# Gate and up weights two channels to a partition, identity products in TensorE's waits, three output tiles summed on TensorE

**Profiler page.** How to read it: one execution, slowest core, us unless ns; L and a number is a source line. 1 busy time by engine, 2 the same in 40 slices (tenths; PEclk the granted TensorE clock), 3 DMA queues, 4 the chain that set the end, 5 groups by cost and what they waited for, 6 DMA issues and landing times. The chain is left out here.

```text
span 625.8 us, 10828 instructions
## 1 busy us (share of the span) xinstructions
PE 521.4 (83%) x2656; PEld 401.3 (64%) x2664; DVE 449.9 (72%) x1397; ACT 369.4 (59%) x998; POOL 284.7 (45%) x289
## 2 busy tenths in 40 slices
PE   7887777778999999999989999999813999999500
PEld 5432443445677887778878789998602888888400
DVE  4559986877979788787676585477530888888658
ACT  2898967647969678695655856656411554545200
POOL 1416544534666466664047127107632455556500
PEclk9877798998999999999999999999955999999855
DMA  7225667555533122200982029302294458986295
GB/s 254 78 75 122 193 173 193 153 172 172 174 102 102 32 77 96 101 2 15 304 241 82 11 69 361 118 1 101 100 318 144 131 158 283 295 270 204 104 398 205
DMA packets 88602, 96.74 MB, mean 155 GB/s; under 512 B 7234, under 2 KB 80602, under 8 KB 87530
## 3 DMA queue, kind: packets, MB, share of 16 engines
q1 hardware_dynamic: 77498, 75.66, 40.2%
q0 software_dynamic: 6144, 17.34, 7.5%
q10 hardware_dynamic: 4912, 3.17, 1.9%
HBM read 60.20 MB, written 35.78 MB: 153 GB/s over the span
## 5 line engine op out<-in xcount | busy, mean ns | idle before, releaser
L985 PE MATMUL ps<-big 128*128 128x256 f32 (+6 forms) x1856 | 434.9, 375 | 29.7 <-DVE ps L1496 9.4
L985 PEld LDWEIGHTS ps<-big 128*128 128x128 f32 (+2 forms) x1864 | 300.8, 182 | 114.0 <-DVE ps L1496 24.1
L615 POOL TENSOR_TENSOR big<-big 128x512 f32<-128x512 f32 x64 | 86.9, 1359 | 123.6 <-DVE big L1505 102.5
L650 POOL DMA_INDIRECT dispatched<-big x64 | 62.7, 980 | 75.1 <-DVE big L1714 41.0
L679 POOL DMA_INDIRECT expert_out<-big x64 | 61.4, 960 | 56.9 <-issue 39.6
L862 ACT ACTIVATE big<-big 128x256 f32<-128x256 f32 x128 | 57.9, 502 | 42.4 <-DVE big L1627 42.4
L1616 DVE CUSTOM_DVE_ANT_0 big<-ps,big 128x256 f32<-128x256 f32 x128 | 49.0, 419 | 33.4 <-PE ps L985 31.0
L851 ACT ACTIVATE big<-big 128x256 f32<-128x256 f32 x128 | 63.4, 499 | 1.0 <-DVE big L1616 0.4
L769 ACT ACTIVATE big<-big 128x255 f32<-128x255 f32 x128 | 56.9, 498 | 1.3 <-issue 0.9
L965 ACT ACTIVATE big<-ps 128x256 f32<-128x256 f32 x64 | 24.6, 384 | 42.1 <-PE ps L1361 41.9
L985 PE MATMUL ps<-big,ident 128*128 128x512 f32 x68 | 44.5, 743 | 1.2 <-POOL big L615 0.9
(11 more groups left out here) (208 smaller groups left out, 650.6 us busy)
## 6 DMA issues: line engine op xcount, KB each, us to landing
dispatched<-initrec SPq DMA_DIRECT2D x8, 1092.0 KB, 9.5
big<-dispatched SPq DMA_DIRECT2D x32, 273.0 KB
big<-state_rows SPq DMA_DIRECT2D x16, 512.0 KB, 5.3
expert_out<-zeros SPq DMA_DIRECT2D x8, 1024.0 KB, 8.0
big<-in_L_ffn_w_gate SPq DMA_DIRECT2D x32, 256.0 KB
big<-in_L_ffn_w_up SPq DMA_DIRECT2D x32, 256.0 KB
big<-in_L_ffn_w_down SPq DMA_DIRECT2D x32, 256.0 KB
big<-expert_out SPq DMA_DIRECT2D x3, 2048.0 KB, 14.0
```

The source lines that it names most:

```text
L615: pool.tensor_tensor(place, hst[s % 2], c_row(s), ALU.mult).then_inc(prod_done, 1)
L650: pool.indirect_dma_start(xg_dram, bass.IndirectOffsetOnAxis(loc[:, (2 * b + h) % 4, i:i + 1], 0), rec[:, (2 * b + h) % 4, :], None).then_ ...
L985: mm = lambda o, a, b, s, e, **k: pe.matmul(o, a, b, start=s, stop=e, **k)
```

**Timings so far.**

| what | value |
|---|---|
| time, median of 3 | 625.25 us |
| profiled execution: its own time, its span | 627.51 us, 625.8 us |
| busy share: PE, DVE, ACT, POOL | 83%, 72%, 59%, 45% |
| mean granted TensorE clock (1.00 is 2.4 GHz) | 0.917 |
| TensorE's last work before the experts' turns, but for the 8 position products at 459.81 to 460.92 | 454.34 us |
| granted clock, 455 to 457 us and 457 to 459 us | 0.95, 0.50 |
| median of a 128x128 fp32 weight load (PEld, L1269) | 141 ns |
| load of `expert_out`, 8 MB, issued | 593.78 us |
| its rate, 604 to 608 us | 426 GB/s |
| VectorE's first instruction of the sums | 598.73 us |
| VectorE, one tile: 1024, 512, 256 columns and the residual | 1.22 + 0.69 + 0.43 + 0.48 us |

**Reference program.**

```python
# E = 64 experts, K = 8 of them for a token, C = 128 slots each, D = 256, F = 128
x2 = x.reshape(T, d)                                   # T = 1024 tokens
logits = x2 @ gate_w.T
probs = softmax(logits)
top_w, top_i = top_k(probs, K)
...
loc = flat_e * C + jnp.minimum(pos, C - 1)
xg = zeros((E*C + 1, d)).at[safe_loc].set(x2[tok])[:E*C].reshape(E, C, d)
h = silu(einsum('ecd,edf->ecf', xg, w_gate)) * einsum('ecd,edf->ecf', xg, w_up)
y = einsum('ecf,efd->ecd', h, w_down).reshape(E * C, d)
y_tok = y[loc] * flat_w[:, None]
out = zeros((T, d)).at[tok].add(y_tok)                 # sum of 8 rows for a token
```

**Change tried.** Gate and up weights are loaded with channels 2p and 2p+1 in partition p, which makes one contiguous kilobyte for each expert and matrix of a partition; the turns of xg take every second column to match, and gate and up lie side by side for a whole expert. TensorE gets products of the identity with itself, whose result nobody reads: 22 after the last logits and 70 once the positions have been used. At the end tiles 2, 4 and 6 are summed on TensorE by eight products with the identity into one bank; the order of the tiles changes, tile 7 is loaded in two halves, and VectorE adds each half onto the residual. Three semaphores are merged into others that count the same events.

```diff
 GATE = 2 * NST + 1
 PAIRED = 2 * NST
 LATE = 2 * NST
-SUMS = ((0, 1), (1, 3), (3, 5), (5, 7), (7, 8))
+
+BY_PE = (2, 4, 6)
+ORDER = (0, 1, 3, 2, 5, 4, 7, 6)
+SUMS = ((0, 1), (1, 3), (3, 5), (5, 6), (6, 7))
...
             def step_one(g):
-                act.wait_ge(exp1_done, g + 1)
-                act.activation(l_of(g), z_of(g), ACT.Identity, bias=1.0).then_inc(one_done, 1)
+                act.wait_ge(exp1_done, g + 2)
+                act.activation(l_of(g), z_of(g), ACT.Identity, bias=1.0).then_inc(one_ln_done, 1)
 
             def step_ln(g):
-                act.wait_ge(exp1_done, g + 1)
+                act.wait_ge(exp1_done, g + 2)
                 act.wait_ge(round_done, g + 1)
-                act.activation(l_of(g), z_of(g), ACT.Ln, bias=1.0).then_inc(ln_done, 1)
+                act.activation(l_of(g), z_of(g), ACT.Ln, bias=1.0).then_inc(one_ln_done, 1)
...
-        yk_ld = [sem(f"yk_ld{r}") for r in range(5)]
+        yk_ld = [sem(f"yk_ld{r}") for r in range(7)]
+        load_of = lambda t: yk_ld[next(i for i, (lo, hi) in enumerate(SUMS) if lo <= t < hi)]
...
             def load_experts(e, place, signal):
 
                 dst = big[:, bass.ds(place * SLOTW, 2 * SLOTW)]
-                gu = dst[:, 0:4 * DM].rearrange("p (w g f) -> p w g f", g=2, f=FE)
+                gu = dst[:, 0:4 * DM].rearrange("p (a g w) -> p a g w", g=2, w=ND * FE)
                 for g, w in enumerate((w_gate, w_up)):
-                    sp.dma_start(gu[:, :, g, :], w[bass.ds(e, 2)].rearrange("a (c p) f -> p (a c) f", p=P)
+                    sp.dma_start(gu[:, :, g, :], w[bass.ds(e, 2)].rearrange("a (p c) f -> p a (c f)", c=ND)
                                  ).then_inc(signal, 16)
...
             for i, (lo, hi) in enumerate(SUMS):
                 src = yk_dram[lo * P * TOPK:hi * P * TOPK, :].rearrange("(t p k) d -> p t (k d)", p=P, k=TOPK)
                 sp.dma_start(yall[:, lo:hi, :], src).then_inc(yk_ld[i], 16)
-            for t in range(NT):
-                sp.wait_ge(out_done, t + 1)
+
+            last = yk_dram[(NT - 1) * P * TOPK:NT * P * TOPK, :].rearrange("(p k) d -> p (k d)", k=TOPK)
+            for h in range(2):
+                half = slice(h * TOPK // 2 * DM, (h + 1) * TOPK // 2 * DM)
+                sp.dma_start(yall[:, NT - 1, half], last[:, half]).then_inc(yk_ld[5 + h], 16)
+            for i, t in enumerate(ORDER):
+                sp.wait_ge(out_done, i + 1)
                 b, h = t // 2, t % 2
                 sp.dma_start(out[b, h * P:(h + 1) * P, :], xres[:, t, :]).then_inc(stored, 16)
...
+            def keep_busy(count):
+
+                for _ in range(count):
+                    mm(M7[:, 0:P], ident[:, :], ident[:, :], True, True)
...
                 for h, at in tail_at(k, 0):
                     if at == 2:
                         logits(NB - 1, h)
+                        if h == 1:
+                            keep_busy(22)
...
                 for c in range(ND):
-                    ins = pe.transpose(bank(r % 2)[:, c * P:(c + 1) * P], xg[:, r, c * P:(c + 1) * P], ident[:, :])
+                    ins = pe.transpose(bank(r % 2)[:, c * P:(c + 1) * P], xg[:, r, c:DM:ND], ident[:, :])
                 ins.then_inc(xgT_ps, 1)
...
+                gu = columns(t, r, low, r % 2 * 2 * DM, 2 * DM).rearrange("p (g c f) -> p g c f", g=2, c=ND)
                 for c in range(ND):
-                    ins = mm(bank(2 + r % 2)[:, 0:2 * FE], xgT[:, r % 2, c],
-                             columns(t, r, low, r % 2 * 2 * DM + c * 2 * FE, 2 * FE), c == 0, c == 1)
+                    ins = mm(v2(bank(2 + r % 2)[:, 0:2 * FE], 2), xgT[:, r % 2, c], gu[:, :, c], c == 0, c == 1)
                 ins.then_inc(gu_ps, 1)
 
...
             pe.wait_ge(pos_used, NT)
+            keep_busy(70)
             pe.wait_ge(ld_pre, 24 * (NSLOT + NMORE))
             run_steps(pe, NE, 8, [(0, xg_turn), (1, gate_up), (2, h_turn), (3, down)], cuts=(NSLOT + NMORE,))
+
+            for i, t in enumerate(BY_PE):
+                pe.wait_ge(load_of(t), 16)
+                for r in range(TOPK):
+                    ins = mm(bank(i)[:, 0:DM], ident[:, :], yall[:, t, r * DM:(r + 1) * DM], r == 0, r == TOPK - 1)
+                ins.then_inc(yd_ps, 1)
...
             run_steps(dve, NE, 8, [(1, gated), (2, rows), (3, weigh)])
 
-            for t in range(NT):
-                y = yall[:, t]
-                dve.wait_ge(yk_ld[(t + 1) // 2], 16)
-                link(dve.tensor_tensor(y[:, 0:4 * DM], y[:, 0:4 * DM], y[:, 4 * DM:8 * DM], ALU.add))
+            def four(y):
                 link(dve.tensor_tensor(y[:, 0:2 * DM], y[:, 0:2 * DM], y[:, 2 * DM:4 * DM], ALU.add))
                 link(dve.tensor_tensor(y[:, 0:DM], y[:, 0:DM], y[:, DM:2 * DM], ALU.add))
-                dve.scalar_tensor_tensor(out=xres[:, t, :], in0=y[:, 0:DM], scalar=tg[:, 3:4], in1=xres[:, t, :],
-                                         op0=ALU.mult, op1=ALU.add).then_inc(out_done, 1)
+
+            def onto(t, total):
+                return dve.scalar_tensor_tensor(out=xres[:, t, :], in0=total, scalar=tg[:, 3:4], in1=xres[:, t, :],
+                                                op0=ALU.mult, op1=ALU.add)
+
+            for t in ORDER:
+                y = yall[:, t]
+                if t in BY_PE:
+                    dve.wait_ge(yd_ps, NE + 1 + BY_PE.index(t))
+                    onto(t, bank(BY_PE.index(t))[:, 0:DM]).then_inc(out_done, 1)
+                elif t < NT - 1:
+                    dve.wait_ge(load_of(t), 16)
+                    link(dve.tensor_tensor(y[:, 0:4 * DM], y[:, 0:4 * DM], y[:, 4 * DM:8 * DM], ALU.add))
+                    four(y)
+                    onto(t, y[:, 0:DM]).then_inc(out_done, 1)
+                else:
+                    dve.wait_ge(yk_ld[5], 16)
+                    four(y[:, 0:4 * DM])
+                    link(onto(t, y[:, 0:DM]))
+                    dve.wait_ge(yk_ld[6], 16)
+                    four(y[:, 4 * DM:])
+                    onto(t, y[:, 4 * DM:5 * DM]).then_inc(out_done, 1)
```

More of the change, by code:

```diff
@@ L280, in flamingo_kernel @@
         stacked, rows_st, rows_ld, zero_done = sem("stacked"), sem("rows_st"), [sem("rows_ld0"), sem("rows_ld1")], sem("zero_done")
-        tanh_done, a_exp, a_neg = sem("tanh_done"), sem("a_exp"), sem("a_neg")
+        tanh_done, a_neg = sem("tanh_done"), sem("a_neg")
         ctxT_ps, ctxT_sb, scaled, inT_ps, inT_sb = (sem("ctxT_ps"), sem("ctxT_sb"), sem("scaled"), sem("inT_ps"),
@@ L286, in flamingo_kernel @@
         xdbl_ps, xdbl_sb, rests, mid_sb = sem("xdbl_ps"), sem("xdbl_sb"), sem("rests"), sem("mid_sb")
-        dt_ps, abs_done, exp1_done, ln_done = sem("dt_ps"), sem("abs_done"), sem("exp1_done"), sem("ln_done")
-        one_done, round_done, clamp_done = sem("one_done"), sem("round_done"), sem("clamp_done")
+        dt_ps, abs_done, exp1_done, one_ln_done = sem("dt_ps"), sem("abs_done"), sem("exp1_done"), sem("one_ln_done")
+        round_done, clamp_done = sem("round_done"), sem("clamp_done")
         relu1_done, dt_done, dtu_done = sem("relu1_done"), sem("dt_done"), sem("dtu_done")
@@ L750, in _ @@
             act.activation(tg[:, :], gates[:, :], ACT.Tanh).then_inc(tanh_done, 1)
-            act.activation(aexp, alog, ACT.Exp).then_inc(a_exp, 1)
+            act.activation(aexp, alog, ACT.Exp).then_inc(exp1_done, 1)
             middle(0)
@@ L1458, in step_round @@
             def step_round(g):
-                dve.wait_ge(one_done, g + 1)
+                dve.wait_ge(one_ln_done, 2 * g + 1)
                 link(dve.scalar_tensor_tensor(out=d_of(g), in0=l_of(g), scalar=-1.0, in1=z_of(g), op0=ALU.add, op1=ALU.subtract))
@@ L1463, in step_log @@
             def step_log(g):
-                dve.wait_ge(ln_done, g + 1)
+                dve.wait_ge(one_ln_done, 2 * g + 2)
                 link(dve.tensor_tensor(d_of(g), l_of(g), d_of(g), ALU.subtract))
@@ L1480, in _ @@
             step_round(0)
-            dve.wait_ge(a_exp, 1)
+            dve.wait_ge(exp1_done, 1)
             dve.tensor_scalar(aneg, aexp, -1.0, None, ALU.mult).then_inc(a_neg, 1)
```

**Effect.** New time over old: 0.9957, so close to no change.

The changed kernel takes 621.54 us (median of 7 runs, 619.50 to 623.25), the kernel before 624.13 us in the runs beside them (7 runs, 623.26 to 625.87). The ratio is 0.9957, with a 95% interval of 0.9939 to 0.9976: 2.6 us are gained, with 1.5 to 3.8 us as the interval. The forecast was 619.1 us, a gain of 6.1 us on 625.25.

The account below looks back on a forecast made before the run. TensorE was taken to bound the experts' turns (unchanged), its wait for dispatched rows to lower the clock before them, and VectorE to bound the end: 625.25 - 1.5 (clock) - 4.7 (end) = 619.1 us, range 615.8 to 622.3.

Parts of the forecast that it names:

- the two terms of the sum: Gains subtracted from 625.25 us: 1.5 us from TensorE's clock before the experts' turns, 4.7 us at the kernel's end.
- faster by over 0.5%: Whole kernel: the outcome of a gain above 0.5%, given 0.87, against 0.07 for within 0.5% and 0.06 for slower.
- Larger pieces and strided turns leave the experts' stretch alone: Experts' turns: TensorE is the limit and never waits for weights, so larger loads and every-second-column turns change nothing.
- The forecast's way to the other side: Experts' turns: every-second-column reads at half speed add 28 us over 64 experts, about 647 us; slower by over 0.5%: 0.06.
- The clock gives 2.3 us, less what the 70 products may delay: 1.5 us: Start of the experts: 4.6 us of half-clock work takes 2.3 us less at full clock; 1.5 us counted as gained.
- the estimate for the clock alone: Start of the experts: some 4.6 us of work at half clock would take 2.3 us with the clock kept up.
- The feared delay: TensorE's wait for dispatched rows: the 70 products, 15 to 20 us, end between 3 us early and 2 us late.
- The end gives 4.7 us: Kernel's end: loads complete at about 616 us, TensorE's tile 6 at about 617, VectorE done at 619.0 instead of 623.66.
- The base of the sum: Whole kernel: the starting time of 625.25 us from which the gains of 1.5 and 4.7 us were subtracted.

**Why the prediction was right in direction and range, and too high in the gain.**

The forecast was 619.1 us, 6.1 us gained, range 615.8 to 622.3. Measured were 621.54 us and 2.6 us at first, and 620.64 us and 3.7 us in a second comparison. The direction and the range held; the gain was overrated, and the two terms of the sum were off in opposite directions, so that one miss hid part of the other: by the traces 5.3 us were gained behind the start of the last logits, of 1.5 and 4.7 us forecast, and that these lie so near to each other is in part luck. The gain by the medians is 0.4% at first and 0.65% then; "faster by over 0.5%", which had been given 87%, is thus not met by the first comparison.

The main cause of the measured gain is two things that the traces separate. Identity products in TensorE's wait keep the clock at full speed and shorten the stretch from the last logits to the last expert product from 134.1 to 134.4 us to 130.6 to 131.0 us; taking only the products away brought 133.9 us back. The sums on TensorE shorten the end, from the first load of the experts' rows to VectorE's last instruction, from 29.7 to 29.9 us to 27.7 to 27.9 us; putting only the old end back gave 29.7 us. Together that is some 5.3 us from the logits to the end of the span (171.6 to 172.1 us before, 166.4 to 166.7 us after).

**"Larger pieces and strided turns leave the experts' stretch alone": right.** With only the old layout put back the stretch took 131.2 us. The forecast's way to the other side, a strided turn at half speed at 28 us, did not come: two gate and up products take 0.86 us in both traces. The median with the old layout was 0.9 to 1.8 us below that of the changed kernel, with overlapping intervals, so a small cost elsewhere is not excluded.

**"The clock gives 2.3 us, less what the 70 products may delay: 1.5 us": right mechanism, undersized.** Measured were 3.0 to 3.9 us over both traces of each kernel, 2.9 to 3.4 us against the kernel without the products. From the start of the experts to their last product it is 2.3 us in the first pair of traces, 108.69 against 106.35 us, and 3.0 us in the second, 109.30 against 106.34 us; the estimate for the clock alone was about right. What was missed lies ahead: the position products also ran at half clock before, and they are on the path to the dispatch. From the logits to the finished slots it took 9.33 us before and 8.89 us after. The rest of the way to the first turn scatters: from the logits to that turn it is 25.7 and 24.8 us in the two traces of before, and 24.7 and 24.2 us in those of the change. The feared delay did not come: the 70 products took 15.9 us, 227 ns each, and ended 1.22 us before the rows had landed. The Trainium skill ("TensorE: Matmul & The Clock Gate", Part 1) calls half speed the default state that activity releases; the trace agrees, with 1.00 instead of 0.50 in the window from 479 to 481 us.

**"The end gives 4.7 us": this step failed; 1.8 to 2.1 us were measured.** What failed in it is the time of the loads. It assumed that all loads would be complete 22.2 us after their issue (616 us in the trace of before), at the steady 426 GB/s, and that VectorE would be done 3.0 us later, 25.2 us after the issue. Measured in the changed kernel: the last part landed after 25.2 us, and VectorE was done 2.5 us later, after 27.7 us. So VectorE's part behind the loads was rated 0.5 us too long, and TensorE held up nothing (it ended tile 6 at 615.30 us, and VectorE took it up at 617.05 us). Two things make the loads late.

First, about 1.5 us are lost to an instruction fetch. With 92 identity products of 128 columns TensorE's program is 368 instructions longer, and a block of instructions is fetched among the loads of the end (that it is a block of TensorE's is inferred from where it moves when only TensorE's instructions are changed): from 603 to 604 us a packet of the instruction queue holds one of the 16 DMA engines, 6.3% of the sixteen. A load raises its semaphore by 16 updates, and whoever waits for it waits for all of them. In the trace of the change 15 of the 16 for tiles 3 and 4 come 14.4 to 14.8 us after the first issue, and one at 16.2 us; one update stays behind the others by 1.5 to 2.0 us in each load from there on. With the wide products all 16 come from 14.3 to 14.8 us. So one part of the loads in sixteen was late, and not the whole stream. Tiles 3 and 4 land 16.1 to 16.2 us after the first issue in all three traces that have such a packet, and 14.7 to 14.9 us in the five that have none among the loads. With the products made twice as wide and half as many, TensorE did the same idle work with 172 instructions fewer, the packet stood at 575 to 580 us, the end took 26.2 us, and the kernel 619.08 us against 620.64 us on the same chip. The products thus gave some 3 us and cost 1.5 us at the end, and without any of them the kernel took 621.45 us, hardly more than with them. The Trainium skill ("Runtime: NRT & Kernel Launch", Instruction fetch mechanics) has instructions fetched by DMA in blocks of 16 KiB, 256 instructions, and calls the cost "mostly hidden". The packet of 0.02 MB agrees with the size; the cost was not hidden here, since the fetch came at the expense of the loads beside it.

Second, about 1 us remains even without the fetch (26.2 instead of 25.2 us). The rate of the loads is not steady to the end: from 609.8 to 611.8 us it is 199 GB/s in the trace of the change, against 391 GB/s in the five microseconds before. This is where tile 7's halves begin, in packets of 4 KB instead of 8 KB. The windows of the changed kernel (length, busy time of PE, PEld, DVE, ACT and POOL, clock, DMA share, GB/s):

```profile
604.63:609.80 5.17, 4.14 (x18) 2.98 (x17) 3.67 (x6) 0.00 (x0) 0.00 (x0) 1.00 1.00 391
609.80:611.80 2.00, 0.22 (x1) 0.22 (x2) 1.90 (x4) 0.00 (x0) 0.00 (x0) 1.00 0.79 199
```

The DMA queue of the loads in 1.5 us of this stretch (packets, MB, share of 16 engines), with the wide products, from 19.5 us after the first issue on (608.25 to 609.75 us):

```profile
q1 hardware_dynamic: 49, 0.20, 77.6%
```

The same with the old end, whose last tile is loaded whole, from 20.0 us after the first issue on (607.25 to 608.75 us):

```profile
q1 hardware_dynamic: 61, 0.50, 105.9%
```

By these shares a packet takes 0.38 us of an engine in the first and 0.42 us in the second, although it carries half as much in the first. Up to tile 6 the loads land alike in both, 19.7 to 19.8 us after the first issue. Where the last tile is loaded whole its last part lands after 22.6 to 22.8 us, and where it is halved, without a fetch among the loads, after 23.6 to 23.7 us. That points to the halves as what costs the loads about 1 us; the two ends differ in the sums on TensorE too, and the halves alone were not run. The stores of finished tiles send nothing there: with the new end their packets of 1 KB begin 22.6 us after the first issue. Why a packet is slow in this stretch, whatever its size (one of 8 KB takes 0.31 us before it), is open. As an estimate, a kernel with tile 7 left whole would end no later: with the last part at 22.7 us, 2.8 us for tile 7 and 0.4 us for tile 6, VectorE would be done after about 25.9 us instead of 26.2.

**The base of the sum.** The traces show 5.2 to 5.4 us between the logits and the end for the pairs, the medians 2.6 and 3.7 us. Ahead of the logits the executions scatter by up to 2.8 us (450.85 to 453.68 us over eight traces), and of the 2.3 us between the two traces of the unchanged kernel (451.39 and 453.68 us) 2.0 arise between 77 and 130 us, where the change does nothing to the work. That makes one pair of traces poor evidence for a total. It doesn't settle why both comparisons of medians gave less than the traces: 5.3 us lies outside the first interval (1.5 to 3.8 us) and just within the second (2.6 to 5.4 us). With the traces at hand, no part ahead of the logits can be named that is longer in the changed kernel; this stays open. A part of the miss is the base: the forecast started from 625.25 us, the median of 3 runs, and the 7 runs beside the changed kernel gave 624.13 us.

**What to carry to other kernels.**

Give work that fills a wait to hold the clock few instructions. Here 37 products of 256 columns kept TensorE busy for 16.24 us and 70 of 128 columns for 15.90 us, with half the instructions, and the fetch moved out of the loads. Before and after any change of the instruction count, look for packets of the instruction queue inside the stretches that DMA bounds, above all where one load is spread over all engines and something waits for it whole. Where two engines share sums behind a stream of loads, forecast the end from when the last load lands in the trace of before (22.8 us after the issue here), and not from the rate in its middle; and ask what smaller pieces do to the rate of the last loads before splitting one.

**What was not expected of the hardware.**

A single instruction packet of 0.02 MB, about 1 us on one DMA engine, put off the landing of a 2 MB load by 1.3 to 1.5 us, and one in 16 parts of every load behind it was late as well. It did so in three traces, where it began 13.2 to 14.0 us after the first issue.

In the stretch in which the last tile is loaded, a packet of 4 KB took as long as one of 8 KB, 0.38 and 0.42 us on average.

The granted clock stayed at 1.00 over the 1.22 us without work between the last identity product and the experts' first turn.
